# Gate and up: the high-by-low product of the last 64 features as two 64-row matmuls side by side, next to the scores

**Trace summary.** The page is one execution under the profiler, slowest core; times in us unless marked ns, Lnnn a source line. Parts: engine busy times, 40 slices in busy tenths (PEclk is TensorE's granted clock), DMA queues, the critical chain, the costliest instruction groups (busy, mean ns, idle before and its releaser), DMA issues.

```text
span 2339.6 us, 60251 instructions
## 1 busy us (share of the span) xinstructions
PE 2217.9 (95%) x18752; PEld 2096.4 (90%) x18752; DVE 1793.6 (77%) x5454; ACT 1342.4 (57%) x5147; POOL 902.6 (39%) x1317
## 2 busy tenths in 40 slices
PE   3699999999999999999999999999999999999997
PEld 3599999999999899999999999989999999999997
DVE  4477777877788777777877777877777877787765
ACT  2565555665555665555665555665555665555662
POOL 2443334343334343334343334343334343334333
PEclk9599999999999999999999999999999999999999
DMA  4211110011110011110011110011110011110000
GB/s 112 73 31 36 35 29 21 18 34 34 34 30 22 17 34 34 34 29 18 20 34 34 34 29 21 17 34 34 34 29 21 18 34 34 34 30 22 16 20 10
DMA packets 60804, 72.27 MB, mean 31 GB/s; under 512 B 14820, under 2 KB 46820, under 8 KB 60760
## 3 DMA queue, kind: packets, MB, share of 16 engines
q1 hardware_dynamic: 51544, 63.02, 9.9%
q0 software_dynamic: 9216, 8.69, 1.5%
HBM read 28.78 MB, written 8.55 MB: 16 GB/s over the span
## 4 chain that ended last, share of the span: by engine, by line
PE 56%; issue 13%; POOL 11%; DVE 9%; ACT 8%; DMA 1%; POOLq 0%; DVEq 0%; SPq 0%; ACTq 0%
PE ps L493 14%; PE ps L403 13%; PE ps L509 8%; PE ps L406 7%; ACT p L624 6%; PE ps L475 4%; POOL h L1107 4%; POOL h_lo L1165 3%; DVE nmx L843 3%; PE ps L365 3%; PE ps L452 2%; DVE xn L818 2%; PE ps L427 1%; PE ps L435 1%; ACT pT L631 1%
## 5 line engine op out<-in xcount | busy, mean ns | idle before, releaser
L1165 POOL TENSOR_TENSOR h_lo<-th,h_hi 128x348 fp32r<-128x348 f32 x384 | 365.9, 970 | 483.0 <-ACT h_hi L643 482.1
L624 ACT ACTIVATE p<-ps,nmx 87x87 f32<-87x87 f32 x1536 | 488.8, 337 | 36.6 <-DVE nmx L843 36.5
L475 PE MATMUL ps<-yT,w_hi 128*128 128x348 f32 x1536 | 494.7, 323 | 0.0
L475 PE MATMUL ps<-yT,w_rest 128*128 128x348 f32 x1536 | 370.0, 322 | 0.0
L493 PE MATMUL ps<-w_down,h_hi 128*116 128x384 f32 x1152 | 336.0, 345 | 0.0
L624 ACT ACTIVATION_READ_ACCUMULATOR p<-ps,nmx 87x1 f32 x1536 | 322.3, 210 | 0.0
L475 PE MATMUL ps<-yT,w_lo 128*128 128x348 f32 x768 | 278.8, 363 | 21.3 <-DVE th L865 16.5
L475 PEld LDWEIGHTS ps<-yT,w_hi 128*128 128x128 f32 x1536 | 291.3, 190 | 0.0
L1107 POOL DMA_INDIRECT h<-in_x_dram,idx x96 | 126.3, 1316 | 372.3 <-issue 330.1
L475 PEld LDWEIGHTS ps<-yT,w_rest 128*128 128x128 f32 x1536 | 269.1, 189 | 0.0
L493 PE MATMUL ps<-w_down,h_lo 128*116 128x256 f32 x1152 | 260.7, 280 | 0.0
(11 more groups left out here) (121 smaller groups left out, 4832.0 us busy)
## 6 DMA issues: line engine op xcount, KB each, us to landing
v<-vt SPq DMA_DIRECT2D x64, 240.0 KB
xt<-in_x_dram SPq DMA_DIRECT2D x32, 336.0 KB
v<-vt SPq DMA_DIRECT2D x64, 144.0 KB
out_dram<-acc SPq DMA_DIRECT2D x32, 252.0 KB
v<-vt SPq DMA_DIRECT2D x64, 48.0 KB
v<-vt SPq DMA_DIRECT2D x64, 39.0 KB
v<-vt SPq DMA_DIRECT2D x64, 30.0 KB
h<-in_x_dram,idx POOLq DMA_INDIRECT x96, 4.0
```

The lines of the kernel that those rows point to most:

```text
L475: last = mm(dst, w[:, c0:c0 + 128], yT[:, xk, :], start=(k == 0), stop=(k == 4))
L624: af(p[:, u % 2, b, :], ps[0:KEEP, u % 2, b * KEEP:(b + 1) * KEEP], ACT.Exp, scale=-1.0, bias=nmx[:, u // 2 % 2, u % 2, b:b + 1], accum_ou ...
L1165: q.tensor_tensor(h_lo[:, c, :], th[:, c % 4, :], h_hi[:, c, :].bitcast(F32), ALU.subtract).then_inc(S["h_los"], 1)
```

**Old kernel.**

| What | Value |
|---|---|
| median time (3 runs: 2338.63 to 2339.08) | 2338.66 us |
| time of the profiled execution | 2341.6 us |
| its span | 2339.6 us |
| mean granted TensorE clock | 0.986 |
| TensorE matmul busy | 2217.9 us (95%) |
| VectorE busy | 1793.6 us (77%) |
| ScalarE busy | 1342.4 us (57%) |
| GpSimd busy | 902.6 us (39%) |
| longest wait of TensorE: transposes for a copy of the transposed weights | 40.5 us in all, 36 times |

**Reference program.**

```python
h = tok(x)                                   # keeps 87 of 125 tokens by a score
h = h + attn(layernorm(h))                   # 12 heads of 64, softmax over 87 tokens
y = layernorm(h)
expert(y) = silu(y @ gate) * (y @ up) @ down # 192 -> 384 -> 192
out = h + expert_shared(y) + sum_e combine_e * expert_e(y)   # 2 of 3 experts, by router
```

**Patch.**

`yT[:, 2]` (low part) is no longer multiplied with all 128 rows of `w_rest`. Gate uses rows 0 to 63 and up rows 64 to 127, each a 64-row matmul into its own bank; to have high weights there, up's low part now stands in rows 0 to 63. The low-by-low product of these features falls away. The pair comes after a chunk's eight full matmuls, or, for the even chunks from 2 on beside attention, before them, directly behind the scores. The scores of pair k + 1 are issued at the end of step k, ahead of `weigh_v(g, k - 1)`, where before they stood at the start of step k + 1.

```diff
@@ -221,6 +221,7 @@
 
 
         TERMS = [(w_lo, 0), (w_hi, 3), (w_rest, 2), (w_rest, 1), (w_hi, 0)]
+        FULL = [(w_lo, 0), (w_hi, 3), (w_rest, 1), (w_hi, 0)]
         CS = NE * NT
 
         def stage_of_rows(m):
@@ -453,7 +454,8 @@
                                   pT[:, odd, b, :], start=True, stop=True)
                 last.then_inc(S["pv_pe"], 1)
 
-            def gate_up(g, c, projected):
+            def gate_up_banks(g, c, projected):
+
                 if c == 0:
                     wait(pe, S["yev_a"], g, 2, 2)
                     wait(pe, S["yev_d"], g, 1, 1)
@@ -462,18 +464,38 @@
                         pe.wait_ge(S["e_los"], len(EP))
                 if c == 0 and not projected:
                     wait(pe, S["comb"], g, CS, 0)
+                if c < 2 and projected:
+                    copied(pe, g + 1, NPR - 1 - (NPR - 1 - 2 * c - 1) % 4)
                 if c >= 2:
                     wait(pe, S["hts"], g, HC, c - 1)
+
+            def gate_up_rows(c, up):
                 e, ic = divmod(c, IC)
+                c0 = 3 * INNER + e * 2 * I + up * I + 128 * ic
+                return bank(GU0 + 2 * (c % 2) + up, 128, TOK), slice(c0, c0 + 128)
+
+            def gate_up_half(g, c, first):
+
                 for up in range(2):
-                    if c < 2 and projected:
-                        m = NPR - 1 - (NPR - 1 - 2 * c - up) % 4
-                        copied(pe, g + 1, m)
-                    dst = bank(GU0 + 2 * (c % 2) + up, 128, TOK)
-                    c0 = 3 * INNER + e * 2 * I + up * I + 128 * ic
-                    for k, (w, xk) in enumerate(TERMS):
-                        last = mm(dst, w[:, c0:c0 + 128], yT[:, xk, :], start=(k == 0), stop=(k == 4))
-                    last.then_inc(S["up_pe" if up else "gate_pe"], 1)
+                    dst, cols = gate_up_rows(c, up)
+                    rows = slice(D2 * up, D2 * (up + 1))
+                    last = mm(dst, w_rest[rows, cols], yT[rows, 2, :], start=first, stop=not first)
+                    if not first:
+                        last.then_inc(S["up_pe" if up else "gate_pe"], 1)
+
+            def gate_up(g, c, projected, half):
+
+                if half != "before":
+                    gate_up_banks(g, c, projected)
+                for up in range(2):
+                    dst, cols = gate_up_rows(c, up)
+                    for k, (w, xk) in enumerate(FULL):
+                        last = mm(dst, w[:, cols], yT[:, xk, :], start=(k == 0 and half != "before"),
+                                  stop=(k == 3 and half == "before"))
+                    if half == "before":
+                        last.then_inc(S["up_pe" if up else "gate_pe"], 1)
+                if half == "after":
+                    gate_up_half(g, c, False)
 
             def down(g, n):
 
@@ -518,22 +540,30 @@
 
             def step(g, ffn, nxt, nxt2, attn=True):
                 for k in range(PH + 1):
-                    if attn and 0 < k < PH:
-                        scores(g, k)
+                    paired = attn and 0 < k < PH
                     if nxt and k == 0:
                         select(g + 1)
                     if attn and k >= 1:
                         transpose_p(g, 2 * k - 2)
                     if ffn:
-                        gate_up(g + -1, 2 * k, attn) if k < PH else down(g + -1, 0)
-                        if k == PH:
+                        if k < PH:
+                            gate_up(g + -1, 2 * k, attn, "before" if paired else "after")
+                        else:
+                            down(g + -1, 0)
                             down(g + -1, 1)
                     if attn and k >= 1:
                         transpose_p(g, 2 * k - 1)
                     if ffn:
-                        gate_up(g + -1, 2 * k + 1, attn) if k < PH else down(g + -1, 2)
-                        if k == PH:
+                        if k < PH:
+                            gate_up(g + -1, 2 * k + 1, attn, "after")
+                        else:
+                            down(g + -1, 2)
                             down(g + -1, 3)
+                    if attn and k + 1 < PH:
+                        scores(g, k + 1)
+                        if ffn:
+                            gate_up_banks(g + -1, 2 * k + 2, attn)
+                            gate_up_half(g + -1, 2 * k + 2, True)
                     if attn and k >= 1:
                         weigh_v(g, k - 1, nxt)
                 if nxt:
@@ -1155,8 +1185,9 @@
                     q.tensor_tensor(w_lo[:, cols], stage_of_rows(m)[:, 0, :], w_hi[:, cols].bitcast(F32),
                                     ALU.subtract).then_inc(S["e_rows"], 1)
                     pool.wait_ge(S["e_rows"], 2 * e + k + 1)
-                    q.tensor_tensor(w_rest[D2:2 * D2, cols], stage_of_rows(m)[D2:2 * D2, 1, :],
-                                    w_rest[D2:2 * D2, cols].bitcast(F32), ALU.subtract).then_inc(S["e_los"], 1)
+                    low = slice(0, D2) if k == 1 else slice(D2, 2 * D2)
+                    q.tensor_tensor(w_rest[low, cols], stage_of_rows(m)[low, 1, :],
+                                    w_rest[low, cols].bitcast(F32), ALU.subtract).then_inc(S["e_los"], 1)
                     pool.wait_ge(S["e_los"], m + 1)
 
             def low_hidden(g, c):
```

**Estimate beforehand.** TensorE was taken to bound each head-pair step, its saving becoming a wait for exponentials: +1.4 us a group, less 0.3, 0.3 and 0.2, gives +0.6; over 31 groups about +19 us, less 4: 2354 us, range 2315 to 2385.

**Outcome.** Slower: a run takes 4.2% more time than it did.

| | before | changed |
|---|---|---|
| median time | 2338.87 us (4 runs beside it) | 2437.96 us (2437.06 to 2439.35) |
| ratio | 1 | 1.0422 (95% interval 1.0406 to 1.0437) |
| profiled execution: time, span | 2341.6, 2339.6 us | 2439.35, 2437.4 us |
| mean granted TensorE clock | 0.986 | 0.986 |
| TensorE matmul busy | 2217.9 us | 2236.5 us |

The kernel is 99 us slower. Of the 31 distances from one `select` to the next, 28 are longer by 3.0 to 3.3 us and the other three by -0.7, 0.4 and 2.0 us; from the last `select` to the last matmul it takes 174.6 us instead of 163.0. The mean granted clock is the same.

The account below looks back on a forecast made before the run.

Parts of the forecast that it names:

- a chunk beside the scores loses 0.12 us: Gate/up chunks: ten matmuls become eight plus a pair; with the 64-row halves side by side a chunk loses about 0.12 us.
- the sign: Whole kernel: slower after the change; chance of slower by over 0.2% 0.55, within 0.2% 0.12, faster by over 0.2% 0.33.
- The bare loop: Head-pair steps: scores, pair, values' product, transposes, exponentials, next scores; an interval of about 6.0 us.
- the length of the loop: Between scores: exponentials start 2.79 us after scores against 2.10, slack takes 0.34; interval about 6.0 us, 0.35 more.
- The 0.2 us given back for the interval that already waited for other work: One interval between scores per group: it already waits for other work, so 0.2 us of the group's +1.4 comes back.
- the chunks away from the scores: Chunks beside no moved scores: their pairs give back about 0.3 us a group.
- the two ends: Group end: about 0.3 us back as exponentials no longer lead; start and last group, which has no scores: 4 us less.
- The strongest way to the other side: Head-pair loop: unseen slack keeps exponentials ahead, most pair saving kept, about 2304 us; faster by over 0.2% given 0.33.

**Why the prediction was wrong.**

**The main cause.** The change placed the scores ahead of the product with the values. The scores wait for the exponentials of the pair before, and between those exponentials and the scores before them now stand the 64-row pair, the values' product, the transposes and ScalarE's work behind them. So three of the four intervals between scores in a group became one closed loop, of 6.4 to 6.7 us, where before the interval was 5.6 to 6.2. In two of the three, ScalarE's list has a copy of the values' product ahead of the next exponentials, and the list is taken in order; in the third the exponentials waited 0.32 us for VectorE's row maxima, which were held up by GpSimd's router sums. With scores and pair put back behind the product, and all 64-row pairs kept, the time fell from 2438.0 to 2363.9 us, 74 of the 99 us. With the scores alone moved in the kernel before, and no pair at all, it rose by 59 us (2397.4 us).

**What was right.** That TensorE bounded the steps; that the exponentials would end later than TensorE arrives; that the time saved becomes a wait (96.7 us of it in the trace, 3.1 before); that a chunk beside the scores loses 0.12 us of TensorE's time (two full matmuls out, 0.31; a pair beside the scores in, 0.19, for which 0.20 was taken without a row that showed it); and the sign. The bare loop was right too: with ScalarE's order changed its length was 6.0 us, as forecast.

**The step that failed: the length of the loop.** The forecast took an interval of about 6.0 us, 0.35 above before, from the time between transposes and exponentials in the old trace. That time held one copy, of the transposed weights. It left out that in every second step ScalarE first copies the values' product, which now starts 0.98 us behind the scores and no longer 0.76 us ahead of them, and then does 0.77 us of high parts of the hidden features, all ahead of the exponentials. The copy of the transposed weights began 0.70 us after its transposes had ended. Measured were 6.67, 6.45 and 6.68 us where before it was 5.58, 6.19 and 5.65. With only ScalarE's list changed, so that the high parts come before that copy, the 0.70 fell to 0.04, the intervals were 6.02, 6.00 and 6.02 us and the kernel 2387.3 us: this order alone was worth 51 us. The 0.2 us given back for the interval that already waited for other work did not come either: it grew by 0.26. Nor do all four intervals lie in the loop: the first, which no longer holds a values' product, fell from 5.60 to 5.26 us. For the four together +1.2 us a group was forecast, and +2.04 was measured.

**The second step that failed: the chunks away from the scores.** Forecast as 0.3 us a group gained, they cost 0.74 in the first step alone, between `select` and the first scores of the loop: 0.50 for a wait and 0.24 for the two pairs there. In the trace of the changed kernel (L482 is the pair, L493 the full matmuls):

```profile
1018.11 0.32 PE L493 MATMUL ps<-yT,w_rest 128*128 128x348 f32 x1
1018.27 0.32 PE L493 MATMUL ps<-yT,w_hi 128*128 128x348 f32 x1
1018.51 0.43 PE L482 MATMUL ps<-yT,w_rest 64*128 64x348 f32 x2
1018.87 0.43 PE L493 MATMUL ps<-yT,w_lo 128*128 128x348 f32 x1
1019.14 0.32 PE L493 MATMUL ps<-yT,w_hi 128*128 128x348 f32 x1
```

From the last full matmul before the pair to the second after it is 0.87 us. At 0.16 a matmul, two full matmuls in place of the pair give 0.64: a pair between full matmuls costs 0.23 us more than what it replaces. The starts around the pair are 0.24, 0.36 and 0.27 us apart, where full matmuls follow each other by 0.16. The Trainium skill says in "TensorEngine Tiling (Array Packing)", Key Properties, that a change of tiling mode drains TensorE; the trace agrees in that these starts lie further apart. Beside the scores, which are 64-row matmuls themselves, a pair added only 0.19 us.

The wait came from the banks: as up's bank was now waited for ahead of gate, the first gate matmul started 0.79 us after `select` instead of 0.30, and 0.36 of it is shown as idle in each of 31 groups. With scores and pair back in place, waiting for each bank apart took the kernel from 2363.9 to 2353.0 us and this step to 3.96 us; full matmuls in the first two chunks took it from there to 2345.4 us and the step to 3.71, as before (3.72).

**The third step that failed: the two ends, a matter of sign.** From the fifth scores on, the forecast gave back 0.3 us, as the exponentials would no longer lead. It took 0.23 us more. The end of the group hangs on those exponentials, by way of VectorE's normalisation; they ended 0.34 us ahead of the fifth scores before and 0.14 us ahead now, so counted from the scores everything behind them is later, not earlier. From the exponentials' end to the fifth product with the values it is 6.6 us in both traces. The forecast also took 4 us off for the start and the last group. But the last step has no attention, and all twelve pairs in it stand between full matmuls: from the last transposes ahead of its gate and up to its first `down` it is 30.7 us where before it was 26.5, and twelve times 0.23 us make 2.8 of these 4.2.

**The strongest way to the other side** was that most of the pairs' gain is kept if the exponentials keep ahead, at 2304 us. With scores back in place and only the pairs beside scores, the exponentials did keep ahead, and still nothing was gained: 2338.5 us, ratio 1.0001 (0.9991 to 1.0011). The first two intervals of a group were 0.15 and 0.12 us shorter, and the next wait, for VectorE behind GpSimd's router sums, grew from 0.38 to 0.70 us. That this chain alone holds the time back is read from the trace; taking it away was not tried.

**What to carry to other kernels.**

When an instruction group is moved ahead of another on the engine that bounds, walk the new loop through the other engines' lists in their program order, with every entry between the late input and the next result, and not only the entries that depend on it. Look also at what stands beside a narrow pair: here it saved 0.12 us beside other 64-row matmuls, and put between full ones it cost 0.23 us more than the two full matmuls it replaced. And a saving on the bounding engine ends at the next wait that hangs on another engine's chain: look for such waits in the old trace (here 0.38 us in every group) before the saving is multiplied by the number of steps.

**What the runs showed of the hardware.**

Two 64-row matmuls of 348 columns on different halves of the rows ran side by side: from their start to the next start it was 0.34 us behind the 64-row scores and 0.36 between full matmuls. Behind the scores they added only 0.19 us, as the distance from the scores to what follows fell from 0.79 to 0.64 us. Just ahead of the values' product, as in the odd chunks of later steps, the pair was about even: 2.07 us from transposes to values' product against 2.03 with full matmuls.
